# Early fillers, one full-array product for the last rows, and a regrouped start of cross-attention

## The edit

- The product of fillers waits for the identity alone, not for a selector mask as well.
- The last context rows of batches 0 and 1 come into one row of a 128x512 tile that VectorE has zeroed, and one product with a matrix of ones spreads them, where four products of a 4-row selector spread all four. One pair of filler records follows it. ScalarE copies the result ahead of its half of the transposed rows. The last rows of batches 2 and 3 are spread by transfers from DRAM.
- The query weights come in two transfers, one for each half of the contraction. The query product runs over the first half for all eight head pairs, then over the second, into eight banks.
- The second part of the key weights comes after the first batch's context; `bq` comes through ScalarE's queue, and the context of batch 3 ahead of the rows of batch 2.
- The four folds come together. The two products of the key bias stand between the first scores, and the four first scores come together, ahead of the first transpose of probabilities. VectorE's and ScalarE's orders follow.

```diff
@@ -54,15 +54,13 @@
 PIECES = 3
 BKD = 130
-SCORES_IN = ((0, 0), (0, 1), (1, 0), (0, 2), (0, 3), (1, 1), (1, 2), (1, 3))
-
 HIGH_AT = ((), ((0, 0),), ((0, 1), (0, 2)), ((1, 0), (1, 1)))
 HIGH_AFTER = {1: ((5, 1), (5, 2)), 2: ((6, 0), (6, 1)), 3: ((6, 2), (7, 0)), 4: ((7, 1), (7, 2)),
               5: ((8, 0), (8, 1)), 6: ((8, 2), (9, 0)), 7: ((9, 1), (9, 2))}
-WARM = {"start": 4, "norm": 8, "features": 7, "mask": 1, "halves": 1, "divide": 3, "copy": 2, "center": 4}
+WARM = {"start": 4, "spread": 1, "norm": 8, "features": 7, "mask": 1, "halves": 1, "divide": 3, "copy": 2, "center": 4}
 QX_BY = {"vector": ((0, 4), (4, 8)), "scalar": ((7, 8), (2, 4)), "pool": ((4, 7), (0, 2))}
...
@@ -199,6 +195,7 @@
         pt_h = [sb(f"pt_h{s}", [P, KT, H * T], F32R) for s in range(2)]
         pt_l = [sb(f"pt_l{s}", [P, KT, H * T], F32R) for s in range(2)]
         AFTER_PROBS = place["at"]
+        last_pad = at(PROBS, "last_pad", [P, 2 * D])
         place["at"] = PROBS
         fm = sb("fm", [P, 2, KC, P])
         fa = sb("fa", [P, 3, 2 * KC * P])
@@ -246,10 +243,10 @@
         fw_h = [at(slot_at[s] + FW * 4, f"fw_h{s}", [P, FW], F32R) for s in range(SLOTS)]
         ps = ctx.enter_context(nc.psum_tensor("ps", [P, 8, 512], F32))
-        LAST_BANK = (4, 5)
-        Q_BANK = (1, 2)
+        LAST_BANK = 1
+        Q_BANK = (4, 0)
         FOLD_BANK = (((4, 5), (6, 7)), ((1, 2), (3, 0)))
-        QB_BANK = 0
+        QB_BANK = 7
         S_BANK = 4
         PT_BANK, U_BANK = (1, 2), (3, 0)
         ATT_BANK = ((4, 5), (6, 7))
...
@@ -357,28 +356,24 @@
         def made_fold(g, dt, odd):
             return ps[:, FOLD_BANK[g][dt][odd], :].rearrange("p (h b q) -> p h b q", h=4, q=T)
-        def made(b, t):
-
-            return SCORES_IN.index((b, t)) + 1 if b < 2 else QT * b + t + 1
-
         def biases(b, t):
-            return t + 1 if b == 0 else QT + 2 * (b - 1) + t // 2 + 1
+            return max(t, 1) if b == 0 else QT + 2 * (b - 1) + t // 2
         block = ctx.enter_context(nc.Block())
-        IDENT, SELECT, EPS_READY, PADS, ALL_MASKS = 2, 4, 6, 9, 14
+        IDENT, ONES, EPS_READY, PADS, ALL_MASKS = 2, 3, 5, 8, 13
         @block.sync
         def _(sp):
             sp.dma_start(x[:], a["x"]).then_inc(ld["x"], 16)
-            sp.dma_start(wq[:], a["wqT"]).then_inc(ld["wq"], 16)
-            sp.dma_start(bq_sb[:], a["bq"]).then_inc(ld["bq"], 16)
-            for i in range(2):
+            for kc in range(KC):
+                sp.dma_start(wq[:, kc], a["wqT"][:, kc]).then_inc(wq_ld[kc], 16)
+
+            def load_wk(i):
                 w = slice(4 * i, 4 * i + 4)
                 sp.dma_start(wk[:, w], a["wk"][:, w]).then_inc(wk_ld[i], 16)
-            sp.dma_start(bk_sb[:], a["bk"]).then_inc(ld["bk"], 16)
             def load_ct(b):
                 sp.dma_start(ct[:, b], a["ctxT"][b]).then_inc(ct_ld[b], 16)
@@ -387,14 +382,22 @@
                 sp.dma_start(cn[:, b], a["ctx"][b, 0:KT * P, :].rearrange("(k p) d -> p k d", p=P)
                              ).then_inc(cn_ld[b], 16)
+            def spread_last(b):
+                sp.dma_start(cn_last[:, b], a["ctx"][b, NK - 1].partition_broadcast(P)).then_inc(cn_ld[b], 16)
+
+            load_wk(0)
             load_ct(0)
+            load_wk(1)
+            sp.dma_start(bk_sb[:], a["bk"]).then_inc(ld["bk"], 16)
             load_ct(1)
             load_cn(0)
             load_ct(2)
             load_cn(1)
+            load_ct(3)
             load_cn(2)
-            load_ct(3)
+            spread_last(2)
             load_cn(3)
+            spread_last(3)
             sp.dma_start(fw_raw[0][:], a["ffn"][:, 0:FW]).then_inc(fw_ld[0], 16)
             sp.dma_start(wv[:], a["wvT"]).then_inc(ld["wv"], 16)
             sp.dma_start(bv_sb[:], a["bv"]).then_inc(ld["bv"], 16)
@@ -434,9 +437,7 @@
             st.link(nc.gpsimd.memset(ident[:], 0.0))
             st.link(nc.gpsimd.affine_select(out=ident[:], in_=ident[:], compare_op=ALU.not_equal, fill=1.0,
                                             base=0, pattern=[[-1, P]], channel_multiplier=1))
-            st.link(nc.gpsimd.memset(sel4[:], 0.0))
-            st.link(nc.gpsimd.affine_select(out=sel4[:], in_=sel4[:], compare_op=ALU.not_equal, fill=1.0,
-                                            base=0, pattern=[[-1, NB], [0, P]], channel_multiplier=1))
+            st.link(nc.gpsimd.memset(ones[:], 1.0))
             st.link(nc.gpsimd.memset(zero[:], 0.0))
             st.link(nc.gpsimd.memset(eps_sb[:], LN_EPS))
             st.link(nc.gpsimd.memset(bkd[:], 0.0))
@@ -476,7 +477,7 @@
                 split(ct_h[s][:], ct_l[s][:], ct[:, b], ct_split, 2 * (b - 1))
             def split_cn(b):
-                pool.wait_ge(cn_ld[b], 16)
+                pool.wait_ge(cn_ld[b], 16 if b < 2 else 32)
                 nc.gpsimd.tensor_tensor(cn[:, b], cn[:, b], cn_last[:, b, None, :].broadcast_to([P, KT, D]),
                                         ALU.subtract).then_inc(cn_split, 1)
@@ -497,12 +498,12 @@
             keep_last(0)
             split_ct(1)
-            pool.wait_ge(last_copied, 2)
+            pool.wait_ge(last_copied, 1)
             split_cn(0)
             split_ct(2)
             split_cn(1)
+            split_ct(3)
             split_cn(2)
-            split_ct(3)
             split_cn(3)
             pool.wait_ge(ld["gate"], 16)
             split(gate_h[:], gate_l[:], gate[:], gate_ready, 0)
@@ -537,7 +538,10 @@
                 nc.scalar.activation(lnt[:, n, 0:1], ln_v[:, n:n + 1], ACT.Exp, scale=-0.5).then_inc(ln_y, 1)
-            act.dma_start(last_rows[:], a["ctx"][:, NK - 1, :]).then_inc(ld["last"], 16)
+            act.wait_ge(pad_clear, 1)
+            act.dma_start(last_pad[0:1, :].rearrange("o (b d) -> o b d", d=D),
+                          a["ctx"][0:2, NK - 1, :].rearrange("(o b) d -> o b d", o=1)).then_inc(ld["last"], 16)
+            act.dma_start(bq_sb[:], a["bq"]).then_inc(ld["bq"], 16)
             nc.scalar.preload_act_table_set("natural_log_exp_and_others")
             act.wait_ge(masks, EPS_READY)
@@ -547,11 +551,9 @@
                 copy(xT[:, 0, :], ps[:, ROWS_BANK[n][0], 0:P]).then_inc(xT_ready["scalar"], 1)
             guess(0)
+            act.wait_ge(last_made, 1)
+            copy(cn_last[:, 0:2, :], ps[:, LAST_BANK, :].rearrange("p (b d) -> p b d", d=D)).then_inc(last_copied, 1)
             copy_rowsT(0)
-            for i in range(2):
-                act.wait_ge(last_made, i + 1)
-                copy(cn_last[:, 2 * i:2 * i + 2, :], ps[:, LAST_BANK[i], :].rearrange("p (b d) -> p b d", d=D)
-                     ).then_inc(last_copied, 1)
             def fold_copies(g, dt):
@@ -583,11 +585,8 @@
             fold_copies(0, 0)
             fold_copies(0, 1)
             fold_copies(1, 0)
-            exp(0, 0)
-            exp(0, 1)
             fold_copies(1, 1)
-            exp(0, 2)
-            exp(0, 3)
+            exps(0)
             for b in range(NB):
                 for k in range(KT):
@@ -731,6 +730,7 @@
                 dve.wait_ge(xT_made, KC * n + 2)
                 V.tensor_copy(xT[:, 1, :], ps[:, ROWS_BANK[n][1], 0:P]).then_inc(xT_ready["vector"], 1)
+            V.memset(last_pad[:], 0.0).then_inc(pad_clear, 1)
             dve.wait_ge(ld["x"], 16)
             layernorm(0, x[:])
             copy_rowsT(0)
@@ -741,7 +741,7 @@
             dve.wait_ge(ld["bq"], 16)
             for i in range(2):
                 dve.wait_ge(q_made, i + 1)
-                V.tensor_tensor(q[:, 4 * i:4 * i + 4, :], bank3(Q_BANK[i], 4),
+                V.tensor_tensor(q[:, 4 * i:4 * i + 4, :], ps[:, Q_BANK[i]:Q_BANK[i] + 4, 0:P],
                                 bq_sb[:, 4 * i:4 * i + 4, None].broadcast_to([P, 4, P]), ALU.add
                                 ).then_inc(q_ready, 1)
@@ -753,11 +753,10 @@
             def query_bias():
                 dve.wait_ge(qb_made, 2)
-                V.tensor_copy(qb[:], ps[:, QB_BANK, P:P + NB * QT].rearrange("p (b t) -> p b t", t=QT)
-                              ).then_inc(qb_ready, 1)
+                made = ps[:, QB_BANK, P:P + NB * QT].rearrange("p (b t) -> p b t", t=QT)
+                st.link(V.tensor_scalar(qbs[:], made, SCALE, None, ALU.mult))
+                V.scalar_tensor_tensor(qb_left[:], made, -SCALE, qbs[:], ALU.mult, ALU.add).then_inc(qb_ready, 1)
                 dve.wait_ge(qb_ready, 2)
-                st.link(V.tensor_scalar(qbs[:], qb[:], SCALE, None, ALU.mult))
-                st.link(V.scalar_tensor_tensor(qb_left[:], qb[:], -SCALE, qbs[:], ALU.mult, ALU.add))
             def maxima(b, i):
@@ -765,17 +764,19 @@
                 tt = slice(2 * i, 2 * i + 2)
                 banks = slice(S_BANK + 2 * i, S_BANK + 2 * i + 2)
                 top = ps[:, S_BANK + 2 * i, NKP + 2:NKP + 4]
-                dve.wait_ge(scores_made, made(b, 2 * i + 1))
+                dve.wait_ge(scores_made, QT * b + 2 * i + 2)
                 st.link(V.tensor_reduce(top, ps[:, banks, 0:NK], AX.X, ALU.max))
```

(147 more changed lines are left out.)

## What the kernel has to compute

```python
x = x + _L0_xattn_ref(_layernorm(x), ctx, ctx, Wq, bq, Wk, bk, Wv, bv, Wo, bo)
x = x + _L0_attn_ref(_layernorm(x), Wq, Wk, Wv, Wo)     # causal linear attention, 16 heads of 16
x = x + _L0_ffn_ref(_layernorm(x), ...)                  # 8 experts, top 2, and 2 shared
# _L0_xattn_ref, 16 heads of 64:
q = (queries @ Wq.T + bq); k = (keys @ Wk.T + bk); v = (values @ Wv.T + bv)
att = softmax(q @ k.T / sqrt(64)); out = (att @ v) @ Wo.T + bo
```

## The kernel as it stood

| | |
|---|---|
| median of 3 runs | 117.95 us (117.86 to 126.3) |
| the profiled execution's own time | 117.9 us |
| its span, slowest core | 116.2 us (cores 114.5 to 116.2) |
| PE busy | 104.9 us, 90% |
| DVE, ACT, POOL busy | 58.7, 62.4, 78.3 us |
| granted TensorE clock | 1.000 (0.999 on core 3) |
| DMA | 18.66 MB, mean 161 GB/s |
| chain that ended last | PE 70%, DVE 22% of the span |

### One profiled run, no edit

The page is one execution under the profiler, slowest core; times in us unless marked ns, Lnnn a source line. Parts: engine busy times, 40 slices in busy tenths (PEclk is TensorE's granted clock), DMA queues, the critical chain, the costliest instruction groups (busy, mean ns, idle before and its releaser), DMA issues.

```text
span 116.2 us, 2431 instructions; the slowest of 8 cores (114.5 to 116.2 us)
## 1 busy us (share of the span) xinstructions
PE 104.9 (90%) x938; PEld 92.8 (80%) x938; DVE 58.7 (50%) x163; ACT 62.4 (54%) x141; POOL 78.3 (67%) x76
## 2 busy tenths in 40 slices
PE   0998999968789999999999796999999999999990
PEld 0867998856667989888788683878989999999980
DVE  0601227867696877961114487457973444223431
ACT  4104009453364769897921299472738687664520
POOL 6500169999006979398999038999705999999800
PEclk9999999999999999999999999999999999999999
DMA  2999999999994000730199999930000850000001
GB/s 61 144 252 248 340 280 255 331 340 266 353 350 175 16 3 3 254 158 0 51 289 263 327 282 301 378 152 0 6 0 0 292 205 0 6 0 0 0 0 48
DMA packets 4853, 18.66 MB, mean 161 GB/s; under 512 B 997, under 2 KB 2282, under 8 KB 3178
## 3 DMA queue, kind: packets, MB, share of 16 engines
q1 hardware_dynamic: 4834, 18.51, 51.1%
q10 hardware_dynamic: 8, 0.00, 0.0%
HBM read 18.38 MB, written 0.13 MB: 159 GB/s over the span
## 4 chain that ended last, share of the span: by engine, by line
PE 70%; DVE 22%; issue 2%; ACT 2%; POOL 1%; POOLq 0%
PE ps L957 6%; PE ps L990 6%; PE ps L959 5%; PE ps L958 5%; PE ps L1238 4%; PE ps L1243 4%; PE ps L1237 4%; PE ps L1037 4%; PE ps L1077 4%; PE ps L965 3%; PE ps L978 3%; PE ps L1148 3%; DVE pr L786 3%; PE ps L1253 3%; PE ps L1091 3%; PE ps L1009 3%
## 5 line engine op out<-in xcount | busy, mean ns | idle before, releaser
L495 POOL TENSOR_TENSOR fw_l<-fw_raw,fw_h 128x768 fp32r<-128x768 f32 (+2 forms) x30 | 50.1, 1704 | 7.5 <-ACT fw_h L524 7.5
L524 ACT ACTIVATE fw_h<-fw_raw 128x768 fp32r<-128x768 f32 (+2 forms) x30 | 21.9, 791 | 0.0
L1237 PE MATMUL ps<-fw_h,x_h 128*128 128x384 f32 (+1 forms) x38 | 13.4, 354 | 0.2 <-ACT x_h L524 0.2
L931 DVE TENSOR_TENSOR hT_l<-ps,hT_h 128x384 fp32r<-128x384 f32 (+1 forms) x10 | 5.3, 530 | 16.3 <-ACT hT_h L524 16.2
L1238 PE MATMUL ps<-fw_l,x_h 128*128 128x384 f32 (+1 forms) x38 | 12.7, 335 | 0.0
L965 PE MATMUL ps<-ident 128*128 128x128 f32 x60 | 9.2, 301 | 2.9 <-POOL sel L438 2.9
L965 PEld LDWEIGHTS ps<-ident 128*128 128x128 f32 x60 | 8.5, 211 | 3.6 <-POOL sel L438 2.9
L566 ACT ACTIVATE ps<-ps,mx 128x257 f32<-128x257 f32 x16 | 7.1, 445 | 7.3 <-DVE mx L777 4.5
L667 ACT ACTIVATE sg<-ps,lnt 128x384 f32<-128x384 f32 (+1 forms) x10 | 5.4, 554 | 8.0 <-PE ps L1243 6.2
L1243 PE MATMUL ps<-fw_h,x_l 128*128 128x384 f32 (+1 forms) x38 | 9.7, 337 | 0.0
L461 POOL TENSOR_TENSOR cn_h<-cn,zero 128x512 fp32r<-128x512 f32 x4 | 4.2, 1038 | 7.5 <-PE ps L959 7.3
(11 more groups left out here) (154 smaller groups left out, 252.0 us busy)
## 6 DMA issues: line engine op xcount, KB each, us to landing
fw_raw<-in_ffn SPq DMA_DIRECT2D x9, 1152.0 KB, 12.7
ct<-in_ctxT SPq DMA_DIRECT2D x4, 258.0 KB, 10.5
wq<-in_wqT SPq DMA_DIRECT2D x1, 1024.0 KB, 8.1
wk<-in_wk SPq DMA_DIRECT2D x2, 512.0 KB, 10.0
cn<-in_ctx SPq DMA_DIRECT2D x4, 256.0 KB, 10.8
wv<-in_wvT SPq DMA_DIRECT2D x1, 1024.0 KB, 15.9
wo<-in_woT SPq DMA_DIRECT2D x1, 1024.0 KB, 19.7
lw<-in_lwT SPq DMA_DIRECT2D x1, 1024.0 KB, 22.2
```

What stands on the lines that cost most here:

```text
L495: nc.gpsimd.tensor_tensor(fw_l[s][:, w], fw_raw[s][:, w], f32(fw_h[s][:, w]), ALU.subtract).then_inc(fw_low, 1)
L524: return nc.scalar.activation(dst, src, ACT.Identity)
L1237: mm(dst, x3_h[:, kc, :], weights(fw_h, kc), start=kc == 0, stop=False)
```

## Timing with the edit

The kernel now needs 6.9% more time.

The changed kernel takes 126.0 us (125.64 to 126.31, four executions) against 117.91 us before (117.68 to 117.95, and one execution of four at 126.3): 1.069 of the time before, with a 95% interval of 1.063 to 1.075. The forecast was 113.5 us.

What follows compares the result with a forecast made beforehand. It took TensorE's order of work to set the stage's end, with key weights bounding the first fold; 3.8 us from the start plus 0.8 from the middle, less 0.2, gave 4.4 us and 113.5 us, range 112.0 to 115.6.

Steps and rivals of the forecast that it cites:

- the granted clock of 1.00 in the profile before: Query product, TensorE: clock read as 1.00, so its early pace of 0.20 us a record was taken as a slow start.
- way to the other side: Key weights landing 3 us later and ScalarE copies of four folds delaying every exponential: 118.5 us; slower given 0.02.
- The spread of the last rows would end near 6 us: Start: one product of 512 columns, 1.9 us instead of 3.78, behind fillers starting about 1.3 us earlier.
- its data now wait for a memset: Start, last context rows: the spreading product's data wait for a memset, so it ends near 6 us.
- The query product would start at 7.4 us and run faster in its second half: Before the folds: begins 2.3 us earlier than 9.76 us; its faster second half saves another 1.5 us.
- The key weights, named as the next bound: First fold: key weights issued about 2.2 us, landing 10.0 us later, hold it until about 12.3 us.
- The middle would give 0.8 us: First fold to fourth normalization: about 12.6 us instead of 13.4, as bias and normalizations follow without folds between.
- the forecast gain of 4.4 us: Whole kernel: 3.8 + 0.8 = 4.6 us, less 0.2 for second key weights behind a context load.
- 3.8 us for the start: Up to the folds: they start about 3.8 us earlier than 16.11 us, the first held until about 12.3.

## Review

### Why the prediction was wrong

**Main cause: TensorE's clock.** The kernel took 126.0 us against 117.9 before. The loss comes from TensorE's granted clock, which fell on one or more pairs of neighbouring cores in 14 of 17 executions of the changed kernel, to a mean of 0.83 to 0.85; in the two profiled ones of these it fell from 1.00 to 0.81 between 16 and 20 us and stayed there. In one of them the cores that fell took 121.4 to 124.0 us and those that didn't 112.8 to 115.6. The same program took 116.6 to 117.3 us where no core fell and 125.2 to 126.3 us where one pair or more did: some 9 us, more than the whole loss of 8.1 us. This is the step that failed: the prediction took the granted clock of 1.00 in the profile before as given for the changed kernel and had no term for it. Its way to the other side, late key weights and late exponentials at 118.5 us, was not the one that came.

**What makes it fall is shown only in part.** The change has two parts: the start, up to the query product, and the middle, the new order of folds (queries by key weights), bias products and first scores. On one chip, with all kernels side by side, 4 of 68 pairs fell in the kernel before (in 4 of 17 executions), 17 of 32 in the changed one (7 of 8), 15 of 24 with the changed start and the old middle (6 of 6). So on that chip the new start is enough to bring it: earlier fillers, the one product of ones, the query weights by contraction half, the order of transfers. With the last rows read ahead of the weights, which cut TensorE's wait for them to 1.3 us on most cores (it was 3.0 to 6.3 us), it was 19 of 28, so a long wait isn't needed; with the wait covered by 16 more fillers 12 of 48. Which part of the start does it stays open, and so does whether the new middle alone would, since that kernel ran only on a second chip. There its four executions had no early fall, but the others hardly had one either: 1 of 20 pairs with the rows early, 2 of 52 in the kernel before. The new start does pack TensorE's work closer: on the 18 cores that fell in a profiled execution the query product had taken 3.8 to 5.1 us, against 4.95 to 6.41 us on the eight cores of before. But with the wait filled it took 3.81 us on all eight cores of both profiled executions, the shortest there is, and that kernel fell least often of the four. (No core fell in those two executions.) An account by dense work alone thus doesn't fit.

**The spread of the last rows would end near 6 us.** It ended near 11.7 us on the slowest core of the profiled execution. The product itself was sized right (forecast 1.9 us, measured 2.05). The step that failed was "its data now wait for a memset", priced as if the transfer took no longer than before. Asked for 0.7 us later and behind the first query weights, 2 KB came at 7.6 to 9.9 us by core. With the rows asked for first, ahead of the weights, into a tile of their own, the kernel took 114.1 us, against about 117.0 us unaltered, both at a clock of 1.00: the wait cost 2.9 us.

**The query product would start at 7.4 us and run faster in its second half.** It started at 12.9 to 13.0 us on the slowest cores, and at 8.3 to 8.9 us with the rows early. It did run faster, as forecast: 3.81 to 5.05 us by core in the profiled execution, against 4.95 to 6.41 before. But a single number for it was wrong: with the rows early it took 3.95 us on one core and 6.24 us on another of the same execution, and the kernel waits for the latter. So even with the rows early the folds of the slowest core began 1.1 us earlier than before instead of 3.8. The key weights, named as the next bound, were a wait of at most 1.4 us there on some cores and none on the slowest.

**The middle would give 0.8 us.** The direction held; the size was 2.8 to 3.0 us. Putting the old middle back into the changed kernel brought it from 117.0 to 119.8 us, and giving the new middle alone to the kernel before brought it from 118.0 to 115.04 us (one execution). From the first fold to the fourth normalization, the last of the first batch's probabilities, it is 13.46 us before and 11.78 us after, so 1.7 us of it are there, where 12.6 was forecast. The rest comes between there and the first exponential of the second batch, 16.52 us behind the first fold before and 13.66 after. The forecast looked no further than the fourth normalization and took the rest as only shifted: that is the term that was mis-sized.

**Summed.** At a clock of 1.00 the forecast gain of 4.4 us became 1.0. With the wait taken away it was 3.9 us, a ratio of 0.967, on a chip where the clock mostly held. Of these the middle gives 2.9, which leaves 1.0 for the rest of the start (a difference, not measured by itself), and the wait takes 2.9 back. That the kernel with the rows early took a time inside the forecast range there says nothing for the forecast's terms, which were wrong both ways: 3.8 us for the start, 0.8 for the middle. On a chip where the clock did not hold, the same kernel took 122.7 us, 1.041 of the time before.

### What to carry to other kernels

On all eight cores the granted clock is part of the result of a change. Read it by core and execution before anything else, count how often it falls in each variant on one chip, in enough executions, and don't take a 1.00 in the kernel before as a property of the chip: here a reordering that was 1 us faster at equal clock lost 8 us by it.

A small transfer that gates the first product belongs ahead of the large ones, into a place that needs nothing cleared first; what must be cleared can be filled from there by an idle engine. Here the 2 KB, put 0.7 us later, behind weights, cost TensorE 3 to 6 us of waiting.

### What the runs showed that I had not expected

The low clock comes and stays by pairs of neighbouring cores, not by die: 0.836 and 0.837 on cores 2 and 3 beside 1.000 on cores 0 and 1 of the same die, in the kernel with the new start and the old middle. In all nine pairs that fell in a profiled execution, the fall came 0.6 to 3.8 us after the second of the two cores had begun its folds, never ahead of that. There is a second form, with a mean of 0.92, seen on one chip only; by its mean it is a later fall, which no kept profile shows.

Fillers aren't free of side effects. With 20 of them at the start in place of 4, the kernel at the high clock was no faster than before (ratio 0.999), though its folds began at 15.73 us on the slowest core, core 5. What ate the lead stands in the timeline near 75 us, first of that core, then of core 1:

```profile
75.03 0.27 PE L972 MATMUL ps<-ident 128*128 128x128 f32 x1 [1.86 <-issue]
```

```profile
75.67 0.27 PE L972 MATMUL ps<-ident 128*128 128x128 f32 x1 [1.83 <-issue]
```

TensorE sat idle ahead of a filler, while it waited for nothing that the profile shows. All eight cores of both profiled executions with 20 fillers have this pause, at the same filler and 0.8 to 2.7 us long; no core of the nine profiles of the other kernels has one. Core 1 had its folds at 16.40 us, 1.35 ahead of the 17.75 of the slowest core with 4 fillers, and led by the same 1.35 us at the linear attention's weights (64.92 against 66.27). At the first product behind the pause it was 0.66 us late (75.78 against 75.12), and it ended at 115.4 us against 115.1. Why 16 more fillers at the start bring a pause 60 us later stays open.

Core 5 paid once more for it, in the window view:

```profile
72.00:75.40 3.40, 1.54 (x13) 1.33 (x13) 0.71 (x3) 1.74 (x3) 3.40 (x3) 1.00 0.33 132
75.40:78.80 3.40, 3.40 (x14) 2.79 (x12) 1.28 (x5) 0.62 (x3) 3.40 (x2) 0.51 0.00 0
```

TensorE was busy for 1.54 of the 3.40 us with the pause in them; then the clock was 0.51, that is 1.2 GHz. Core 1, busy for 1.84 us of the same stretch, kept 1.00.
